# A decoder layer of 16 sequences on one core: last step and last part as one list per engine, first x behind two weights, the shift of the second norm on GpSimd

## What was changed

The last step and the tail become one list per engine, `tail(i)`, with an order of its own; `step(i)` loses the `more` flag and has a new order too, and so has `start()`. The first x is loaded as four transfers, two per half of the partitions, one for each sequence: ScalarE's two stay first, and SyncE's two come behind Wf and Wc. The x of the second pair is loaded by SyncE alone. `b_mean` is kept negated, and the product of it and `b_rstd` moves from VectorE to GpSimd, right behind the reciprocal root. `scale_quarter` (the columns' operation) moves behind the first gate of C. No operation on the data is added or left out beyond that.

```diff
         def _(sp):
+            def load_first_x():
+                for b in range(2):
+                    sp.dma_start(batches(x_in[part(0), b * ST:(b + 1) * ST, :]), x_rows[0][:, b:b + 1, :])\
+                      .then_inc(first_here[b], 16)
             def start():
-                load_x(0)
                 load_weight(prob[:, :, :], rows(wf), w_here[F])
                 load_weight(fin[:, :, :], rows(wc)[:, 2:4, :], w_here[C][1])
                 load_weight(cx[:, :, :], rows(wc)[:, 0:2, :], w_here[C][0])
+                load_first_x()
                 load_weight(res[:, :, :], rows(wr), w_here[R])
...
         def _(pool):
                 rsqrt(b_rstd[:, b * ST:(b + 1) * ST], b_ve[:, b * ST:(b + 1) * ST], ST, b_rstd_done)
+                pool.wait_ge(b_rstd_done, n + 1)
+                pool.tensor_tensor(b_nb[:, b * ST:(b + 1) * ST], b_mean[:, b * ST:(b + 1) * ST],
+                                   b_rstd[:, b * ST:(b + 1) * ST], ALU.mult).then_inc(b_nb_done, 1)
...
         def _(act):
-                load_half_x(0)
+                load_half_x()
                 load_columns()
+                norm_x(0, 0)
+                norm_x(0, 1)
                 w_high(F, 0, prob[:, 0, :])
                 w_high(F, 1, prob[:, 1, :])
-                norm_x(0, 0)
-                norm_x(0, 1)
                 w_high(F, 2, prob[:, 2, :])
                 w_high(F, 3, prob[:, 3, :])
...
         def _(pe):
+            def tail(i):
+                gates(i, 12, 5)
...
+                gates(i, 36, 3)
+                score_high(SA, n1, 1, 3)
+                gates(i, 39, 1)
+                score_low(SA, n1, 3)
...
+                mean_over(SA, n1)
+                second_over(SA, n1)
+                gates(i, 40, 2)
+                attn_out_high(SA, n1, 0)
+                attn_out_low(SA, n1, 0)
+                gates(i, 42, 1)
+                attn_out_high(SA, n1, 1)
+                gates(i, 43, 1)
+                attn_out_low(SA, n1, 1)
+                turn_z(SA, n1, 0)
+                gates(i, 44, 1)
+                turn_z(SA, n1, 1)
+                feed_high(SA, n1, 0)
+                gates(i, 45, 1)
+                feed_high(SA, n1, 1)
+                gates(i, 46, 2)
+                mix_high(i, 0, 0)
...
         def _(dve):
             def stat_x(t, q):
-                dve.wait_ge(x_here, t * 32 + 32)
+                if t == 0:
+                    dve.wait_ge(first_here[q // ST], 32)
+                else:
+                    dve.wait_ge(x_here, t * 32)
...
-            def shift_b(n, b):
-                cut = slice(b * ST, (b + 1) * ST)
-                dve.wait_ge(b_rstd_done, n + 1)
-                dve.scalar_tensor_tensor(out=b_nb[:, cut], in0=b_mean[:, cut], scalar=-1.0, in1=b_rstd[:, cut],
-                                         op0=ALU.mult, op1=ALU.mult).then_inc(b_nb_done, 1)
...
             def start():
                 aggr_x(0)
                 shift_x(0)
-                scale_quarter()
+                norm_x(0, 2)
+                norm_x(0, 3)
                 w_low(F, 0, prob[:, 0, :])
-                norm_x(0, 2)
                 w_low(F, 1, prob[:, 1, :])
-                norm_x(0, 3)
...
                 ternary(0)
+                gate_c(0, 0)
+                scale_quarter()
...
             start()
             for i in range(1, PAIRS - 1):
-                step(i, True)
-            step(PAIRS - 1, False)
-            tail(2 * PAIRS - 2, 2 * PAIRS - 1)
+                step(i)
+            tail(PAIRS - 1)
```

More of the change, by code:

```diff
@@ L183, in build @@
         Y = [W[0], W[3], W[1], W[2]]
+        first_here = [sem(f"first_here_{b}") for b in range(2)]
         x_here = sem("x_here")
@@ new lines, in tail @@
+                ctx_plus(SA, n1, 1, 1)
+                top_down(i, 6)
+                top_down(i, 5)
+                norm_t(SA, n1)
+                top_down(i, 4)
+                down_product(pool, i, 3)
+                down_join(pool, i, 3)
+                sum_sq(i, 1)
+                sum_sq(i, 2)
+                sum_sq(i, 3)
+                fin_sum(SA, n1, 1, 0)
+                norm_c(SA, n1)
+                fin_sum(SA, n1, 1, 1)
+                norm_m(i)
+                ctx_low(SA, i * 2, 1)
@@ new lines, in step @@
+                norm_x(i + 1, 2)
+                norm_x(i + 1, 3)
+                gate_r(i, 1)
+                pt_high(SA, n1, 0)
+                pt_high(SA, n1, 1)
+                pt_high(SA, n1, 2)
+                pt_high(SA, n1, 3)
+                gate_r(i, 2)
+                xt_high(i + 1, 0)
+                xt_high(i + 1, 1)
+                relu_high(SA, n1)
+                gate_r(i, 3)
+                xt_high(i + 1, 2)
+                xt_high(i + 1, 3)
+                centre_c(SA, n1, 1, 0)
@@ new lines, in step @@
+                centre_c(SA, n1, 1, 1)
+                square_c(SA, n1, 1, 0)
+                z_high(SA, n1, 0)
+                z_high(SA, n1, 1)
+                z_high(SA, n1, 2)
+                square_h(i, 0)
+                square_c(SA, n1, 1, 1)
+                z_high(SA, n1, 3)
+                square_h(i, 1)
+                ctx_high(SA, m0, 0)
+                rh_high(i, 0)
+                rh_high(i, 1)
+                rh_high(i, 2)
+                square_h(i, 2)
+                gate_c(i + 1, 0)
@@ new lines, in step @@
+                ctx_high(SA, m0, 1)
+                square_h(i, 3)
+                rh_high(i, 3)
+                square_b(m0, 0, 0)
+                square_b(m0, 0, 1)
+                gate_f(i + 1, 0)
+                f_less(i + 1, 0)
+                gate_f(i + 1, 1)
+                norm_f(SA, m0, 0, 0)
+                fx_high(SA, m0, 0, 0)
+                square_b(m1, 1, 0)
+                norm_f(SA, m0, 0, 1)
+                fx_high(SA, m0, 0, 1)
+                f_less(i + 1, 1)
+                square_b(m1, 1, 1)
@@ new lines, in step, with tail @@
+                f_full(i + 1, 0)
+                f_full(i + 1, 1)
+            def tail(i):
+                n0, n1, m0, m1 = i * 2 - 2, i * 2 - 1, i * 2, i * 2 + 1
+                gate_c(i, 1)
+                phi_high(SA, n0)
+                gt_copy(SA, n0, 0)
+                theta_high(SA, n0)
+                g_high(SA, n0)
+                exp(SA, n0, 0)
+                exp(SA, n0, 1)
+                gate_f(i, 2)
+                exp(SA, n0, 2)
+                f_less(i, 2)
+                exp(SA, n0, 3)
+                norm_f(SA, n1, 1, 0)
+                gate_c(i, 2)
+                norm_f(SA, n1, 1, 1)
+                pt_high(SA, n0, 0)
+                pt_high(SA, n0, 1)
+                pt_high(SA, n0, 2)
+                pt_high(SA, n0, 3)
+                f_full(i, 2)
+                fx_high(SA, n1, 1, 0)
+                gate_f(i, 3)
+                fx_high(SA, n1, 1, 1)
+                f_less(i, 3)
+                f_full(i, 3)
+                relu_high(SA, n0)
+                gate_c(i, 3)
+                centre_c(SA, n0, 0, 0)
+                centre_c(SA, n0, 0, 1)
+                z_high(SA, n0, 0)
+                z_high(SA, n0, 1)
+                z_high(SA, n0, 2)
+                z_high(SA, n0, 3)
+                square_c(SA, n0, 0, 0)
+                square_c(SA, n0, 0, 1)
@@ new lines, in tail @@
+                theta_high(SA, m0)
+                phi_high(SA, m0)
+                norm_f(SB, m1, 1, 0)
+                gt_copy(SA, m0, 0)
+                fx_high(SB, m1, 1, 0)
+                norm_f(SB, m1, 1, 1)
+                g_high(SA, m0)
+                exp(SA, m0, 0)
+                fx_high(SB, m1, 1, 1)
+                theta_high(SB, m1)
+                exp(SA, m0, 1)
+                exp(SA, m0, 2)
+                exp(SA, m0, 3)
+                phi_high(SB, m1)
+                gt_copy(SB, m1, 1)
@@ new lines, in tail @@
+                pt_high(SA, m0, 0)
+                g_high(SB, m1)
+                pt_high(SA, m0, 1)
+                pt_high(SA, m0, 2)
+                pt_high(SA, m0, 3)
+                exp(SB, m1, 0)
+                exp(SB, m1, 1)
+                exp(SB, m1, 2)
+                exp(SB, m1, 3)
+                pt_high(SB, m1, 0)
+                pt_high(SB, m1, 1)
+                pt_high(SB, m1, 2)
+                relu_high(SA, m0)
+                pt_high(SB, m1, 3)
+                centre_c(SA, m0, 0, 0)
@@ L1575, in step @@
                 score_low(SA, n0, 3)
-                gates(i, 18, 4)
+                gates(i, 19, 4)
                 turn_prob(SA, n0, 0)
@@ L1627, in step @@
                 score_low(SA, n1, 2)
+                gates(i, 35, 1)
                 score_high(SA, n1, 1, 3)
@@ L1643, in step @@
                 gates(i, 42, 2)
[L1644 removed]
+                transpose_x(i + 1, 0)
                 mean_over(SA, n1)
@@ new lines, in tail @@
+                phi_low(SA, n1, 0)
+                theta_high(SA, n1, 1, 0)
+                theta_high(SA, n1, 1, 1)
+                theta_low(SA, n1, 0)
```

(205 more changed lines are left out.)

902 lines of the change are left out of this document (464 added, 438 removed).

## What the kernel has to compute

```python
def layer(x, ctx):
    x = x + attn(_layernorm(x))              # first norm: of x
    x = x + xattn(_layernorm(x), ctx)        # second norm: the kernel's norm "b"
    x = x + ffn(_layernorm(x))
    return x

def attn(x):                                 # gates R, F, C and a scan over the 256 rows
    r, f, c = silu(x @ Wr), sigmoid(x @ Wf), silu(x @ Wc)
    _, h = associative_scan(lambda a, b: (a[0] * b[0], b[0] * a[1] + (1 - b[0]) * b[1]), (f, c))
    return r * rmsnorm(h, ln_scale) @ Wo

def xattn(a, b):                             # latent width 128, softmax of 512 x 512
    theta, phi, g = theta_w . b + theta_b, phi_w . a + phi_b, g_w . a + g_b
    t = softmax(theta . phi) . g
    h = relu((t - mean(t)) * rsqrt(var(t) + eps) * ln_gamma + ln_beta)
    return out_w . h + out_b + b

def ffn(x):
    return layernorm(x, gamma, beta) @ ternary(w).T + bias
```

## Baseline

| | |
|---|---|
| median of 3 runs | 742.68 us (742.1 to 744.5) |
| profiled execution | 744.51 us, its span 742.7 us |
| TensorE busy | 700.6 us (94%), 3298 matmuls |
| VectorE busy | 623.3 us (84%) |
| ScalarE busy | 449.6 us (61%) |
| GpSimd busy | 369.7 us (50%) |
| DMA moved | 40.81 MB, mean 55 GB/s |
| mean granted TensorE clock | 0.992 |
| chain that ended last | PE 79%, DVE 12%, issue 3%, ACT 2% |

### Profiler output for the unedited kernel

The page is one execution under the profiler, slowest core; times in us unless marked ns, Lnnn a source line. Parts: engine busy times, 40 slices in busy tenths (PEclk is TensorE's granted clock), DMA queues, the critical chain, the costliest instruction groups (busy, mean ns, idle before and its releaser), DMA issues.

```text
span 742.7 us, 10751 instructions
## 1 busy us (share of the span) xinstructions
PE 700.6 (94%) x3298; PEld 555.9 (75%) x3298; DVE 623.3 (84%) x1399; ACT 449.6 (61%) x907; POOL 369.7 (50%) x502
## 2 busy tenths in 40 slices
PE   0999999999999999999999999999999999989986
PEld 0786777788777877788778887788777887767664
DVE  2897688996999878996989969997889968888785
ACT  2654586556674486555765576655855666634954
POOL 1144546544465447545475435555475444754413
PEclk9999999999999999999999999999999999998999
DMA  7621302014011312014020130213020120203002
GB/s 226 195 75 30 85 1 58 1 57 114 2 57 38 92 42 57 2 58 113 1 58 1 64 108 0 58 57 98 17 57 1 56 86 1 57 1 114 1 1 57
DMA packets 15897, 40.81 MB, mean 55 GB/s; under 512 B 4192, under 2 KB 4704, under 8 KB 15840
## 3 DMA queue, kind: packets, MB, share of 16 engines
q1 hardware_dynamic: 13376, 39.07, 18.5%
q10 hardware_dynamic: 2464, 1.06, 0.8%
HBM read 31.73 MB, written 8.39 MB: 54 GB/s over the span
## 4 chain that ended last, share of the span: by engine, by line
PE 79%; DVE 12%; issue 3%; ACT 2%; POOL 1%; ACTq 1%; DMA 1%; DVEq 0%; POOLq 0%
PE z L1238 11%; PE z L1244 11%; PE z L1241 11%; PE work L1462 4%; PE work L1261 3%; PE work L1267 3%; PE work L1453 3%; PE work L1262 3%; PE work L1394 3%; DVE cs L1901 2%; PE work L1376 2%; PE work L1285 2%; PE work L1286 2%; PE work L1382 2%; PE work L1400 2%
## 5 line engine op out<-in xcount | busy, mean ns | idle before, releaser
L539 POOL TENSOR_TENSOR per_row<-per_row,minus_half 128x2 f32<-128x2 f32 (+1 forms) x47 | 42.4, 905 | 94.3 <-DVE per_row L1953 56.6
L603 POOL TENSOR_TENSOR fs<-fs 128x512 f32<-128x512 f32 x24 | 33.0, 1376 | 59.5 <-ACT fs L844 59.3
L1238 PE MATMUL z<-xt_hi,wr_hi 128*128 128x512 f32 x128 | 53.9, 421 | 1.2 <-DVE r L1868 1.2
L1238 PE MATMUL z<-xt_hi,wf_hi 128*128 128x512 f32 x128 | 52.9, 414 | 0.0
L559 POOL TENSOR_TENSOR tt<-fs,cs 128x256 f32<-128x256 f32 x32 | 29.9, 933 | 44.2 <-ACT fs L834 22.0
L1244 PE MATMUL z<-xt_lo,wf_hi 128*128 128x512 f32 x128 | 51.3, 401 | 0.0
L1238 PE MATMUL z<-xt_hi,wc_hi 128*128 128x512 f32 x128 | 51.0, 399 | 0.0
L1261 PE MATMUL work<-wo_hi,pt_hi 128*128 128x512 f32 x128 | 51.0, 398 | 0.1
L1241 PE MATMUL z<-xt_hi,wr_lo 128*128 128x512 f32 x128 | 50.8, 397 | 0.0
L1262 PE MATMUL work<-wo_lo,pt_hi 128*128 128x512 f32 x128 | 50.7, 396 | 0.0
L1241 PE MATMUL z<-xt_hi,wc_lo 128*128 128x512 f32 x128 | 50.6, 395 | 0.0
(11 more groups left out here) (284 smaller groups left out, 2259.2 us busy)
## 6 DMA issues: line engine op xcount, KB each, us to landing
res<-in_x_dram SPq DMA_DIRECT2D x32, 256.0 KB, 3.9
cx<-in_ctx_dram SPq DMA_DIRECT2D x30, 256.0 KB, 3.9
out_dram<-fin SPq DMA_DIRECT2D x30, 256.0 KB, 4.0
x_in<-in_x_dram SPq DMA_DIRECT2D x14, 512.0 KB, 7.3
x_in<-in_x_dram ACTq DMA_DIRECT2D x2, 512.0 KB, 7.8
prob<-in_L_attn_Wf_dram SPq DMA_DIRECT2D x1, 1024.0 KB, 9.8
res<-in_L_attn_Wr_dram SPq DMA_DIRECT2D x1, 1024.0 KB, 13.2
prob<-in_L_ffn_weight_dram SPq DMA_DIRECT2D x1, 1024.0 KB, 5.0
```

The lines of the kernel that those rows point to most:

```text
L539: pool.tensor_tensor(out_ap, in_ap, minus_half[:, 0:width], ALU.pow).then_inc(done, 1)
L1238: pe.matmul(bank[:, :], w_hi[m][:, k, cut], xt_hi[:, k, :], start=(k == 0), stop=False)
```

## Timing with the edit

Change in run time: +1.7%.

The changed kernel takes 754.99 us (median of 4 runs, 752.4 to 761.17) against 743.03 us before: 1.0171 times as long, 95% interval 1.0107 to 1.0235. It is slower by 12.0 us.

What follows compares the result with a forecast made beforehand. TensorE was taken to bound the middle, with gains only at the two ends: 742.7 + 0.5 (start) - 1 (steps) - 5 (end) = 737.2 us, 8 times in 10 between 729.5 and 744.0 us.

Steps and rivals of the forecast that it cites:

- The start: Before the first gates: wait for the columns removed, but x and the high halves of Wf late; counted as +0.5 us.
- the landing of x: Start: SyncE's half of x, queued behind 2 MB of weights, there at about 13.5 us instead of 8.87 us.
- the late high halves of Wf: Start: high halves of Wf come after ScalarE's norm and delay the first gates; no separate size, within the start's +0.5 us.
- the removed wait for the columns: Start: VectorE's 4.07 us wait for the small columns before finishing the norm is taken off the path.
- The steps: Order within a step shuffled, one tiny VectorE operation to GpSimd; 0.6 us visible idle per 100 us; -1 us in all.
- GpSimd's shift: Steps: GpSimd takes over one tiny VectorE operation; no size of its own, within the steps' -1 us.
- The end: Last step and tail: about 4 of the 8.1 us around 670 us and 1 us near 710 us won: -5 us.
- the new list has gates left for the gap behind the attention of the 14th sequence: End, around 670 us: with VectorE's reciprocal work reordered, expected to win about 4 of 8.1 us there.
- The strongest way to the other side: Late x and Wf halves delay first gates by 4 us, VectorE keeps the end: 746 us; chance of slower 0.15.

## Afterwards

### Why the prediction was wrong

The forecast was 737.2 us (729.5 to 744.0), faster by 5.5 us; measured were 755.0 us, slower by 12.0. The main cause is in three pieces, all of them order: first x behind weights, the order of six steps, the order of the last step. SyncE's half of the first x went behind 2 MB of weights: with it ahead again and all else as changed the kernel took 748.2 us, 4.5 over the kernel before in place of 12.0. The new order of the six steps made five of them 0.9 to 1.1 us longer, 4.8 us in all: with the old one the kernel took 750.6 us. The new order of the last step left TensorE waiting: with the old one the kernel took 752.3 us. All three put back gave 741.2 us, 2.4 below the kernel before.

**The start, forecast +0.5 us.** It cost 2.9 us. The mechanism was seen and mis-sized in two terms. The first is the landing of x. The prediction added up the DMA rates of the kernel before to the 3.1 MB that are queued up to the end of x, put x at 13.5 us and the first matmul at 19.6, 0.3 us earlier than before. In the changed kernel the rates do reach 3.15 MB at 13.5 us, but x was there at 15.0 us, and the first matmul came at 21.2, 1.3 us later than before. The step that failed is taking the moment when the bytes have moved for the landing. From one to the other it was 1.5 us here and 1.4 to 1.6 us in four other traces with this start, which had x at 14.0 to 14.5 us (so up to 1 us of the lateness is chance; pair 0 was still done 1.8 to 2.6 us later than before in them). Some 0.8 to 1.1 us of it, in the five traces, lies between the end of x's last packet (14.1 us in the changed kernel) and the signal of its landing. From x to the first matmul it was 6.2 us (6.1 forecast).

The second term is what comes behind the first matmul, forecast as some 0.8 us (the 0.5 and the 0.3 us) for the late high halves of Wf and measured as 1.5 us: 69.5 us up to pair 0's last Wo product in place of 68.0. At the gates it does not show: up to the 256th of the 302 matmuls in this stretch it is 57.9 us in both kernels. Near the end TensorE waits 1.6 us (at 83.4 us) for ScalarE's high half of that product's operand, also in the run with x first, and the kernel before has no such wait there; which move of the start list makes it was not tried.

The Trainium skill, "DMA: Bandwidth & Descriptors", section "Issuing engines are not separate DMA queues", says that transfers started by different engines run on the same DMA engines and interleave. The trace agrees: ScalarE's two quarters of x, issued at 0.74 and 1.33 us with nothing before them in its own queue, landed at 7.2 and 9.4 us beside SyncE's weights, and at 5.4 and 7.0 us in the kernel that has SyncE's x ahead of the weights.

The prediction also did not ask what the start could be without the late x. With x first, TensorE begins at 13.8 us, 6.0 us earlier than before. Pair 0 is then done 4.1 to 4.5 us earlier than before; 1.2 us of it is x landing at 7.6 us in place of 8.9, in smaller transfers, and the other 2.9 to 3.3 us are what is left of the removed wait for the columns (4.1 us before) with the new start list around it; the two were not run apart. The place of x in SyncE's queue took that and more.

**The steps, forecast -1 us.** They cost +4.8 us. The prediction took the 0.6 us of visible idle time per 100 us as the room, and a shuffled order as harmless. In a step TensorE starts a matmul of 512 columns every 233 ns with hardly a gap: at the steady distances the 409 matmuls of a step take 84.2 of the 86.0 us. So at most 1.8 us a step can be won there, and much more can be lost. Half of the loss (6.0 us of waiting in place of 3.6 in 100 to 600 us) is at one seam, where the scores of a pair's second sequence wait for VectorE's low half of phi. VectorE gets there through a serial piece: residual behind the last feed-forward matmul, low half of the context (1.3 us), scan product (2.3 us), low half of phi. The new list had moved three matmuls from behind the feed-forward products to ahead of them, so TensorE had less to do meanwhile. Moving them back alone made it worse (760.2 us), since ScalarE's list held the context halves behind a copy that waited for one of the three; with the copy moved as well, the wait halved and the period fell from 87.1 to 86.65 us. The rest is small: 0.04 to 0.15 us at some six other seams of each step. Which moves make those was not tried.

**GpSimd's shift.** That GpSimd takes over the shift of the second norm was forecast as tiny, and so it is: with it kept and the old order of the steps the period is 86.1 us, that of before.

**The end, forecast -5 us.** Last step and last two sequences together cost +3.2 us (140.3 against 137.1). The prediction took the new list to give back 4 us of idle time and half clock around 670 us and 1 us near 710. The step that failed is "the new list has gates left for the gap behind the attention of the 14th sequence". Six matmuls of gates did move behind that attention, but they were taken from ahead of the transposes of its probabilities, and VectorE's list had scan operations put between the row maxima there: the low halves of the transposed probabilities began 12.6 us after the end of the residual before and 14.4 us after it now. TensorE waited 0.8 us ahead of the scores, 2.6 us for the probabilities and 4.9 us for what comes behind them, 8.3 us in all against 5.3 before, and it was at half clock for 6.8 us in this step as before. That the order of this step costs the time is shown by putting it back; which of its moves does was read from the trace and not tried. The 3.3 us gained behind the last Wo product were not a gain of the new order of the last two sequences: with the old order of the last step they are gone (52.9 us).

**The strongest way to the other side**, 746 us by a late x, late halves of Wf and an end that stays where it is, had the late x in it, but not the steps, which no sentence priced as a loss, nor an end that gets longer.

**Behind the last Wo product** it is 49.8 us after the new last step and 52.9 after the old one, with the same 192 matmuls. The traces show two pieces. Four traces have the 49.8 us and no stretch at half clock there but for the very last microseconds; three have 52.9 to 53.1 us and 3.4 us at half clock (716 to 720 us in the kernel before); the one run that has such a stretch behind the new last step ends at 51.1, so the stretch is worth about 1.3 us. The other piece is a wait of 1.9 us for GpSimd, 3 us behind the last Wo product, in both kernels that have the old last step put back. There GpSimd makes both low halves of the 15th sequence's context behind a norm that waits for VectorE, and they are done 3.1 us behind the start of that product. In the changed kernel one of the two (1.3 us) stands ahead of the norm, and the norm itself comes 1.3 us earlier against the product, so both are done 0.6 us behind it and TensorE does not wait. That move, in the list that lost, may be worth keeping. It was read from the traces: a kernel with the old last step and this move alone was not run. Why the stretch at half clock comes and goes stays open.

### What to carry to other kernels

When the first tile's load is put behind anything, price it up to the signal of its landing and not only up to the moment when its bytes have moved (1.4 to 1.6 us apart here), and first ask for the opposite order: here the same list with x first was about 7 us faster. Where TensorE's stream has no gaps, a new order can mostly lose; look for the serial piece on another engine that each seam waits for, and count the matmuls that cover it. Lists of several engines are one schedule: a move in one that is right by itself may block the head of another.

### What the runs showed of the hardware

VectorE's subtraction of two SBUF tiles (cz_lo, 128x512) takes 0.68 us by itself and 1.28 us when GpSimd makes the same half of the other tile at that time. Both cases stand in the timelines of 380 to 391 us of the kernel before and of 385 to 396 us of the changed one, VectorE and GpSimd; first before:

```profile
383.97 1.30 POOL L327 TENSOR_TENSOR cz_lo<-cx,cz_hi 128x512 fp32r<-128x512 f32 x1 [1.79 <-PE work L1462]
...
384.62 0.66 DVE L1800 SCALAR_TENSOR_TENSOR per_row<-a_mv,per_row 128x4 f32<-128x4 f32 x1
...
385.21 0.68 DVE L327 TENSOR_TENSOR cz_lo<-cx,cz_hi 128x512 fp32r<-128x512 f32 x1
```

```profile
389.00 1.30 POOL L328 TENSOR_TENSOR cz_lo<-cx,cz_hi 128x512 fp32r<-128x512 f32 x1 [1.38 <-PE work L1595]
...
389.56 1.28 DVE L328 TENSOR_TENSOR cz_lo<-cx,cz_hi 128x512 fp32r<-128x512 f32 x1
```

Before, the small shift of the first norm (L1800) took that collision, 0.66 us in place of the 0.16 us of the start. Without it there the next VectorE operation took the wait over: 1.28 us in place of the 1.34 us of the two. The Trainium skill, "SBUF — State Buffer", section "SBUF: two separate sides", says that VectorE with two SBUF inputs and GpSimd hold the shared ports exclusively, one after the other; the trace agrees, as VectorE's operation, begun at 389.56 us, ends at 390.84 us, 0.54 us behind the end of GpSimd's (390.30).

A change of shape costs TensorE nothing that shows. Behind a group of 128-column transposes the second 512-column matmul is recorded 316 ns after the first, where the distance is otherwise 233 ns, which looks like a loss of some 80 ns. But the first is recorded only 28 ns behind the last transpose, where transposes are 109 ns apart: 344 ns over both distances in place of 342 (medians of 53 to 60 places in 100 to 600 us, in both kernels). Distances are to be added up over such a change, not read one by one.

The start varies from one kernel to the next though its list is the same: five profiles with the same start list but different later lists had pair 0 done between 89.65 and 90.73 us, which bounds what one trace can tell of a start.
